# Attention tiles taken in pairs, score products on two row halves of TensorE, and a sorting network whose runs all rise

## The diff under test

Both attentions take tiles in pairs (16 steps in place of 32). The query of a whole sequence (512 columns) is made by one product and stands in `yst` twice, on partitions 0 to 63 and 64 to 127; the scores of the pair's two tiles are two products, one from each half of the rows, into two banks. For that the dense attention's `xT_2` is written on both halves by the turn (two copies per block), and the bucket attention's keys are made on 128 partitions. `prob`, `probT` are indexed by the tile in its pair, the outputs of a pair go to two column ranges of one bank, and ScalarE's order in the dense attention becomes: copy of the turned tile u of pair i, exponential of tile u of pair i+1. VectorE does two sort stages right after a pair's maxima and 23 spread over the 16 steps; in the bucket attention its instructions take two tiles at once, apart from the first addition. In the sorting network every run rises: the first stage of each size compares with the mirrored partner (a reversed operand), and every stage is two instructions on 1024 elements.

```diff
-        yst = sb("yst", [D, 2, P])
+        yst = big[:, 2048:3072].rearrange("p (a n) -> p a n", a=2)
...
@@ -229,6 +230,7 @@
             return sums[i][:, (first - off) * SC:(end - off) * SC]
         UP = (0, 1, 4, 5)
+        SCORES = ((0, 1), (4, 5))
...
                 size, m = SORT[n]
                 cur, nxt = (key_a, key_b) if n % 2 == 0 else (key_b, key_a)
-                both = size < EC
-                x, y = (v.rearrange("p (n r k u m) -> p n r k u m", r=2 if both else 1, u=2, m=m,
-                                    k=size // (2 * m)) for v in (cur, nxt))
-                for r in range(2 if both else 1):
-                    lo, hi = x[:, :, r, :, 0, :], x[:, :, r, :, 1, :]
-                    ops = (ALU.min, ALU.max) if r == 0 else (ALU.max, ALU.min)
-                    dve.tensor_tensor(y[:, :, r, :, 0, :], lo, hi, ops[0])
-                    ins = dve.tensor_tensor(y[:, :, r, :, 1, :], lo, hi, ops[1])
-                seq_(ins)
+                x, y = (v.rearrange("p (k u m) -> p k u m", u=2, m=m) for v in (cur, nxt))
+                lo, hi = x[:, :, 0, :], x[:, :, 1, :]
+                lo2, hi2 = (lo[:, :, ::-1], hi[:, :, ::-1]) if 2 * m == size and m > 1 else (lo, hi)
+                dve.tensor_tensor(y[:, :, 0, :], lo, hi2, ALU.min)
+                seq_(dve.tensor_tensor(y[:, :, 1, :], hi, lo2, ALU.max))
...
             dve.memset(flags[:, 1:2], 0.0).then_inc(sem("xn_ready"), 1)
             sort_stages(TURNING)
-            def att_add(it):
-                a = it % 2
-                dve.wait_ge(sem("prob_ready"), it + 1)
-                seq_(dve.reciprocal(mx[:, a, 3:4], mx[:, a, 2:3]))
-                dve.wait_ge(sem("att_out"), it + 1)
-                dve.scalar_tensor_tensor(out=h[:, it, :], in0=bank[4 + a][:, 0:D], scalar=mx[:, a, 3:4],
-                                         in1=h[:, it, :], op0=ALU.mult, op1=ALU.add).then_inc(sem("att_added"), 1)
-
-            for it in range(T):
-                a = it % 2
-
-                dve.wait_ge(sem("scores_ready"), it + 1)
-                seq_(dve.tensor_reduce(mx[:, a, 0:1], bank[a][:, :], AX, ALU.max))
-                dve.tensor_scalar(mx[:, a, 1:2], mx[:, a, 0:1], -float(D) ** -0.5, None, ALU.mult)\
+            def att_add(i):
+
+                a = i % 2
+                dve.wait_ge(sem("prob_ready"), 2 * i + 2)
+                seq_(dve.reciprocal(mx[:, a, 3, :], mx[:, a, 2, :]))
+                dve.wait_ge(sem("att_out"), i + 1)
+                for u in range(2):
+                    ins = dve.scalar_tensor_tensor(out=h[:, 2 * i + u, :], in0=bank[7][:, u * D:(u + 1) * D],
+                                                   scalar=mx[:, a, 3, u:u + 1], in1=h[:, 2 * i + u, :],
+                                                   op0=ALU.mult, op1=ALU.add)
+                ins.then_inc(sem("att_added"), 1)
+
+            PAIRS = T // 2
+            for i in range(PAIRS):
+                a = i % 2
+                for u in range(2):
+                    dve.wait_ge(sem("scores_ready"), 2 * i + u + 1)
+                    ins = dve.tensor_reduce(mx[:, a, 0, u:u + 1], bank[SCORES[a][u]][:, :], AX, ALU.max)
+                seq_(ins)
+                dve.tensor_scalar(mx[:, a, 1, :], mx[:, a, 0, :], -float(D) ** -0.5, None, ALU.mult)\
                    .then_inc(sem("max_ready"), 1)
-                sort_stages(1)
-                if it >= 1:
-                    att_add(it - 1)
-
-                sort_stages((it + 1) * LEFT // T - it * LEFT // T)
-            att_add(T - 1)
-            dve.wait_ge(sem("att_added"), T)
+                sort_stages(2)
+                if i >= 1:
+                    att_add(i - 1)
+
+                sort_stages((i + 1) * LEFT // PAIRS - i * LEFT // PAIRS)
+            att_add(PAIRS - 1)
+            dve.wait_ge(sem("att_added"), PAIRS)
...
-            seq_(dve.tensor_copy(kT, bank[3][0:D, 0:S * M]))
+            seq_(dve.tensor_copy(kT, bank[3][:, 0:S * M]))
             for s in range(S):
-                dve.tensor_tensor(k_bd[:, s], kT[:, s * M:(s + 1) * M].unsqueeze(1).broadcast_to([D, AH, M]),
+                dve.tensor_tensor(k_bd[:, s], kT[:, s * M:(s + 1) * M].unsqueeze(1).broadcast_to([P, AH, M]),
...
             dve.wait_ge(sem("kv_made"), S)
             dve.memset(flags[:, 9:10], 0.0).then_inc(sem("kv_ready"), 1)
-            def lsh_shift(it, a, b):
-
-                s3 = score[:, a, :].rearrange("p (h m) -> p h m", h=AH)
-                dve.wait_ge(sem("lsh_scores"), it + 1)
-                dve.tensor_tensor(s3, bank[a][:, 0:AH * M].rearrange("p (h m) -> p h m", h=AH),
-                                  counts[:, bass.ds(b * M, M)].unsqueeze(1).broadcast_to([P, AH, M]), ALU.add)\
-                   .then_inc(sem("lsh_shift_step"), 1)
-                dve.wait_ge(sem("lsh_shift_step"), 2 * it + 1)
+            def lsh_shift(i):
+
+                a, b = i % 2, i // 2
+                s3 = score[:, a, :].rearrange("p (h m) -> p h m", m=M)
+                for u in range(2):
+                    dve.wait_ge(sem("lsh_scores"), 2 * i + u + 1)
+                    ins = dve.tensor_tensor(s3[:, u * AH:(u + 1) * AH, :],
+                                            bank[SCORES[a][u]][:, 0:AH * M].rearrange("p (h m) -> p h m", h=AH),
+                                            counts[:, b * M:(b + 1) * M].unsqueeze(1).broadcast_to([P, AH, M]), ALU.add)
+                ins.then_inc(sem("lsh_shift_step"), 1)
+                dve.wait_ge(sem("lsh_shift_step"), 2 * i + 1)
                 dve.tensor_reduce(head_st[:, a, 0, :], s3, AX, ALU.max).then_inc(sem("lsh_shift_step"), 1)
-                dve.wait_ge(sem("lsh_shift_step"), 2 * it + 2)
...
             act.activation(w_g[:, :], bank[6][0:D, 0:2 * D], ACT.Copy).then_inc(sem("g_ready"), 1)
             layer_norm(xn[:, :, :])
-            turn(False)
-            def y_copy(it, a):
-                act.wait_ge(sem("y_psum"), it + 1)
-                act.activation(yst[:, a, :], bank[6 + a][0:D, 0:P], ACT.Copy).then_inc(sem("y_ready"), 1)
-
-            y_copy(0, 0)
-            for b in range(S):
-                for q in range(TB):
-                    a = q % 2
-                    it = TB * b + q
-
-                    y_copy(it + 1, 1 - a)
-                    act.wait_ge(sem("max_ready"), it + 1)
-                    act.activation(prob[:, a, :], bank[a][:, :], ACT.Exp, bias=mx[:, a, 1:2],
-                                   scale=float(D) ** -0.5, accum_out=mx[:, a, 2:3]).then_inc(sem("prob_ready"), 1)
-                    act.wait_ge(sem("probT_psum"), it + 1)
-                    act.activation(probT[:, a, :], bank[2 + a][:, :], ACT.Copy).then_inc(sem("probT_ready"), 1)
+            turn()
+            def y_copy(b):
+                act.wait_ge(sem("y_psum"), b + 1)
+                act.activation(yst[:, b % 2, :], bank[6][:, :], ACT.Copy).then_inc(sem("y_ready"), 1)
+
+            def att_exp(i, u):
+                a = i % 2
+                act.wait_ge(sem("max_ready"), i + 1)
+                act.activation(prob[:, u, :], bank[SCORES[a][u]][:, :], ACT.Exp, bias=mx[:, a, 1, u:u + 1],
+                               scale=float(D) ** -0.5, accum_out=mx[:, a, 2, u:u + 1]).then_inc(sem("prob_ready"), 1)
+
+            y_copy(0)
+            att_exp(0, 0)
+            att_exp(0, 1)
+            for i in range(T // 2):
+                if i % 2 == 0 and i // 2 + 1 < S:
+                    y_copy(i // 2 + 1)
+                for u in range(2):
+                    act.wait_ge(sem("probT_psum"), 2 * i + u + 1)
+                    act.activation(probT[:, u, :], bank[2 + u][:, :], ACT.Copy).then_inc(sem("probT_ready"), 1)
+                    if i + 1 < T // 2:
+                        att_exp(i + 1, u)
             layer_norm(xn[:, :, :])
             turn()
...
-            def lq_copy(it, a):
-                act.wait_ge(sem("lq_psum"), it + 1)
-                act.activation(yst[:, a, :], bank[6 + a][0:D, 0:P], ACT.Copy).then_inc(sem("lq_ready"), 1)
-
-            lq_copy(0, 0)
-            for b in range(S):
-                for q in range(TB):
-                    a = q % 2
-                    it = TB * b + q
-                    lq_copy(it + 1, 1 - a)
-                    act.wait_ge(sem("lsh_shifted"), it + 1)
-                    act.activation(score[:, a, :], score[:, a, :], ACT.Exp, scale=float(DH) ** -0.5)\
-                       .then_inc(sem("lsh_exp"), 1)
-                    act.wait_ge(sem("lshT_psum"), it + 1)
-                    act.activation(scoreT[:, a, :], bank[2 + a][:, 0:2 * P], ACT.Copy).then_inc(sem("lshT"), 1)
+            def lq_copy(b):
+                act.wait_ge(sem("lq_psum"), b + 1)
+                act.activation(yst[:, b % 2, :], bank[6][:, :], ACT.Copy).then_inc(sem("lq_ready"), 1)
+
+            lq_copy(0)
+            for i in range(T // 2):
+                a = i % 2
+                if i % 2 == 0 and i // 2 + 1 < S:
+                    lq_copy(i // 2 + 1)
```

(231 more changed lines are left out.)

32 lines of the change are left out of this document (15 added, 17 removed).

## The computation

```python
# dense attention of layer 0, for each sequence; x is (8, 512, 64)
q = x @ Wq.T ; k = x @ Wk.T
out = softmax(q @ k.T * 64**-0.5) @ x
# graph layer of layer 0: 262144 edges; segment_max / segment_sum over the edges of each
# target node, repeated edges counted as often as they stand in the list

# bucket attention of layer 1: 8 heads of width 8, M = 32 bucket keys per sequence
pooled = einsum('bnf,bhni->bhif', x_, one_hot(buckets)) / (count + 1e-20)
k, v = split(pooled.reshape(B, 32, 64) @ kv_w)
attn = softmax(where(count >= 1, q @ k.T * 8**-0.5, -max))     # (8, 8 heads, 512, 32)
x = x + attn @ v
```

## The kernel as it stood

| what | value |
|---|---|
| time, median of 3 runs | 1136.6 us (1132.89 to 1137.58) |
| profiled execution, its own time | 1133.61 us |
| span of that execution | 1131.9 us |
| busy: TensorE, VectorE, ScalarE | 79%, 68%, 33% |
| 140 to 260 us (dense attention): TensorE busy, VectorE busy, granted clock | 120.0 us, 113.5 us, 0.50 |
| 730 to 780 us (bucket attention): the same | 50.0 us, 31.9 us, 0.50 |
| dense attention: first query product to last addition | 87.78 to 271.62 us |
| bucket attention: first query product to last addition | 705.80 to 821.80 us |
| copy of one turned block of 512 columns by ScalarE (64 x 512) | 0.59 us |
| 64-row products of the perceptrons on two row halves: 320 records | mean 645 ns each, 90.6 us together |

### Profiler output for the unedited kernel

How to read it: one execution, slowest core, us unless ns; L and a number is a source line. 1 busy time by engine, 2 the same in 40 slices (tenths; PEclk the granted TensorE clock), 3 DMA queues, 4 the chain that set the end, 5 groups by cost and what they waited for, 6 DMA issues and landing times.

```text
span 1131.9 us, 12656 instructions
## 1 busy us (share of the span) xinstructions
PE 899.4 (79%) x4619; PEld 626.0 (55%) x4622; DVE 768.3 (68%) x1464; ACT 368.5 (33%) x755; POOL 181.3 (16%) x233
## 2 busy tenths in 40 slices
PE   0959999995739889997289075999939459999997
PEld 0745666664627665666157064566616337777775
DVE  3969999999949999985668924666652454444443
ACT  0124222222345444442134210322243314444442
POOL 2000000000067777777000000000000000000000
PEclk9656555555559999988589555555559559999998
DMA  6300000000031000011000000000000000000001
GB/s 199 55 0 1 1 1 1 0 1 0 2 20 9 8 9 9 9 9 8 1 1 1 0 1 1 0 1 1 0 0 1 0 1 1 1 1 1 1 1 38
DMA packets 32204, 11.08 MB, mean 10 GB/s; under 512 B 27218, under 2 KB 31634, under 8 KB 31762
## 3 DMA queue, kind: packets, MB, share of 16 engines
q1 hardware_dynamic: 27026, 8.64, 3.7%
q0 software_dynamic: 5120, 1.65, 2.0%
HBM read 8.77 MB, written 1.51 MB: 9 GB/s over the span
## 4 chain that ended last, share of the span: by engine, by line
PE 61%; POOL 16%; DVE 13%; issue 6%; ACT 2%; DMA 1%; DVEq 0%; POOLq 0%; ACTq 0%
PE bank L1173 38%; PE bank L1410 15%; POOL arena L386 9%; POOL x L386 5%; PE bank L1232 3%; PE bank L1184 2%; PE bank L1463 2%; DVE tmp L451 1%; DVE stat L446 1%; DVE stat L455 1%; DVE xn L461 1%; DMA tab_src<-src_rows 1%; ACT xT L1035 1%; ACT xT L1034 1%; DVE arena L507 0%
## 5 line engine op out<-in xcount | busy, mean ns | idle before, releaser
L1410 PEld LDWEIGHTS bank<-w,spread 128*128 128x128 f32 x1280 | 148.8, 191 | 62.2 <-DVE mout L901 52.6
L1410 PE MATMUL bank<-w,spread 128*128 128x64 f32 x1280 | 159.6, 278 | 2.9 <-ACT spread L1135 2.7
L1135 ACT ACTIVATE spread<-bank,b 128x512 f32<-128x512 f32 x160 | 100.9, 683 | 130.5 <-PE bank L1173 130.4
L901 DVE TENSOR_TENSOR mout<-bank,b_all 128x256 f32<-128x256 f32 x96 | 40.7, 424 | 110.1 <-PE bank L1410 109.7
L386 POOL DMA_INDIRECT arena<-tab_src,e_idx x104 | 109.9, 1056 | 31.7 <-issue 31.7
L1173 PE MATMUL bank<-xT,w 64*128 64x512 f32 x320 | 90.6, 645 | 0.0
L506 DVE TENSOR_TENSOR arena<-arena 128x512 f32<-128x512 f32 (+1 forms) x121 | 89.4, 739 | 0.4
L507 DVE TENSOR_TENSOR arena<-arena 128x512 f32<-128x512 f32 (+1 forms) x121 | 89.5, 740 | 0.0
L1347 PE MATMUL bank<-spread 128*128 128x320 f32 (+10 forms) x240 | 68.0, 443 | 14.6 <-DVE spread L812 14.6
L386 POOL DMA_INDIRECT x<-tab_src,e_idx x56 | 61.9, 1105 | 24.1 <-issue 16.8
L1173 PE MATMUL bank<-xT,yst 64*128 64x512 f32 x64 | 64.9, 1115 | 0.7 <-ACT yst L1056 0.7
(11 more groups left out here) (306 smaller groups left out, 1539.9 us busy)
## 6 DMA issues: line engine op xcount, KB each, us to landing
spread<-in_x SPq DMA_DIRECT2D x1, 2048.0 KB
e_idx<-in_L_ffn_edge_index SPq DMA_DIRECT2D x1, 2048.0 KB, 11.5
arena<-tab_src,e_idx POOLq DMA_INDIRECT x104, 2.7
w<-in_L_ffn_W SPq DMA_DIRECT2D x3, 512.0 KB, 7.8
out_h<-h SPq DMA_DIRECT2D x1, 1024.0 KB, 6.2
x<-tab_src,e_idx POOLq DMA_INDIRECT x56, 2.4
w<-in_L_ffn_W SPq DMA_DIRECT2D x3, 128.0 KB, 8.5
tab_src<-src_rows SPq DMA_DIRECT2D x1, 320.0 KB, 7.2
```

The source lines that it names most:

```text
L1135: act.activation(hid[:, g % 4, :], bank[UP[g % 4]][:, :], ACT.Gelu, bias=b1[:, s:s + 1])\
L1410: ins = pe.matmul(o[:, t * D:(t + 1) * D], hid[:, g % 4, t * P:(t + 1) * P], w2[:, s, :], start=(k == 0 and t == 0), stop=(k == HB - 1), s ...
```

## Timing with the edit

New time over old: 0.9623, so faster.

The kernel takes 1093.38 us (median of 4 runs, 1088.71 to 1095.17) against 1136.56 us, a ratio of 0.9623 with a 95% interval of 0.9598 to 0.9647: 43.2 us less. The profiled execution took 1088.71 us with a span of 1086.9 us (1131.9 before).

| stage | before | after | difference |
|---|---|---|---|
| dense attention, with its later start after the turn (87.78 to 92.17 us) | ended at 271.62 us | ended at 263.87 us | -7.8 |
| bucket attention | 116.0 us (705.80 to 821.80) | 81.6 us (695.83 to 777.4) | -34.4 |
| everything else | | | -2.8 |

The account below looks back on a forecast made before the run. TensorE at half clock was taken to set the pace where the change acts, VectorE leading the dense attention afterwards. Bucket attention -20 us and dense attention about 0 gave 1116 us, range 1105 to 1129 us.

Parts of the forecast that it names:

- the pair's sum of 5.6 us: Bucket attention: a pair of tiles falls from 7.1 to about 5.6 us on TensorE; sixteen pairs save 24 us.
- Half a query: Bucket attention: one 512-column query of some 2.0 us, serving a whole sequence, replaces four of 0.79 us.
- The price of the scores: Bucket attention: two tiles' scores side by side cost about 1.2 us a pair, where they cost two times 1.2.
- TensorE sets the pace in this stage: Bucket attention: TensorE paces a pair at about 5.6 us; VectorE needs some 3.9 us of it.
- A longer first and last step: Bucket attention: the longer first and last steps give back 3 to 4 us, leaving net -20 us.
- net about 0 forecast: Dense attention: 10 us saved by the pairs, against some 4 us for the turn and 6 us at start and end.
- VectorE would lead after the change: Dense attention: TensorE's pair falls from 11.4 to about 9 us, but VectorE then leads with 10.8 us.
- The longer turn: Dense attention: the turn makes sixteen copies of 0.59 us in place of eight, some 4 us longer.
- the longer first and last steps: Dense attention: a pair's first query, copy and scores and the last output add 6 us.
- the pair's 10.8 us: Dense attention: VectorE's pair, with sort 8.2, maxima and additions 2.1, waits some 0.5; against 11.4 us it saves 10 us.
- The rival: Both attentions: row halves run one after the other, bucket pair 6.8 us, bucket gain nothing, near 1143 us; slower given 0.06.
- What the sorting network brought: Dense attention: four instructions of 684 ns become two of 1218, overlapping to 2.5 and 2.4 us a stage; little saved.

## Looking back

### Why the prediction was right about what sets the pace and wrong about the sizes

The forecast was 1116 us, 20 us less than before, with 1105 to 1129 as its range; measured were 1093.4 us, 43.2 less and below the range.

**The main cause of the gain is the bucket attention.** With it alone changed the kernel took 1102.1 us, 34.6 us below the 1136.7 of before in the same series, and its stage went from 116.0 to 81.6 us. The granted clock was 0.50 in the stage in both kernels. Two things make the gain up. With both tiles' scores on one row half the stage took 94.3 us, so that the row halves are 12.7 us. The other 21.7 us came with the pairs, and they match the price of changing between 64-row products (query, scores) and 128-row ones (outputs, transposes): a tile made two such changes there and back, a pair makes one where two tiles made four. One more there and back per pair, put in with the same columns, lengthened a pair from 4.76 to 5.25 us, and three times 0.49 us over 16 pairs is an estimate of 23.5 us. That the three removed changes cost as much as the one put in was not run; in the steady steps it fits, as a pair fell by 2.31 us, of which 0.84 are the row halves and 1.47 are left. More groups without a change of rows cost nothing (2.65 us for outputs and transposes taken by turns, against 2.75 one after the other), nor did more waits that are already met (the stage stayed at 81.6 us). The Trainium skill, on the page TensorEngine Tiling (Array Packing), section Tiling Modes, says that changing the tiling mode drains the engine. The trace agrees in part: the weight port stood idle for 0.65 us ahead of the transposes that follow 64-row products and for 0.33 us ahead of the 64-row scores that follow transposes. It stood idle neither between outputs and transposes nor ahead of a query that followed the outputs, though the latter is a change of rows too. How the 0.49 us come out of these gaps is open.

**The step that failed for the bucket stage** was the pair's sum of 5.6 us, for 4.76 measured. It took off what the scores and the single query save and left the rest of the old pair as it was, so that it put what fewer changes of rows save at nothing. A tile of the kernel before, timeline, with its next query at 743.16 us and its next scores at 744.93 us:

```profile
742.55 0.69 PE L1463 MATMUL bank<-ident,arena 128*128 128x128 f32 x2
...
743.89 1.11 PE L1173 MATMUL bank<-arena 128*128 128x64 f32 x4
```

From start to start the transposes took 0.61 us a tile and the outputs 1.04, so 1.2 and 2.1 us for two tiles, where a pair took 0.99 and 1.76. The old slots contained the changes of rows, which the pairing takes away. Half a query was put at 1.0 us where 0.85 was measured (1.69 us of a query in front of the scores). The sum leaned to the high side as well: 1.2 for the scores and 1.0 for half a query with these 2.1 and 1.2 make 5.5 us, and the durations that the forecast itself took off the 7.1 us make 5.3. The price of the scores was right (1.2 us forecast, 1.16 measured), though only 0.84 of the 1.14 us that they lost came from the row halves, and that TensorE sets the pace in this stage was right too. A longer first and last step should have given back 3 to 4 us; 16 pairs saved 37 us and the stage 34.4, so it was 2 to 3.

**Dense attention, net about 0 forecast, -7.8 us measured.** That VectorE would lead after the change was right. With both tiles' dense scores on one row half, 1.6 us a pair longer on TensorE, the stage lost under 8 of 26 us, and with the old sorting network, on VectorE alone, it lost 4.3 us. The longer turn was right as well: the stage began 4.4 us later, for the 4 forecast. So were the longer first and last steps: beyond 16 pairs of 10.24 us the stage took 7.9 us, where before it took 1.4 us beyond 32 tiles of 5.70, so 6.4 us more, for the 6 forecast. The term that was off is the pair's 10.8 us: 10.24 were measured, 9 us less over 16 pairs, and that covers the difference. VectorE waited 0.23 us a pair for the output products (3.7 us in all), not 0.5: they had been put at the pace of before (1.97 us a tile busy), and took 3.47 us for a pair from start to start. The rest is VectorE's own work, about 10.0 us a pair by these numbers, not 10.3.

**The rival did not occur**: it had the two row halves run one after the other, which would have ended near 1143 us. In the bucket attention two tiles' scores took 1.16 us on two halves and 2.00 us on one.

What the sorting network brought is small, as forecast: four instructions of 512 elements and two of 1024 overlap to nearly the same time; putting the old network back lengthened the dense attention by 4.3 us and the kernel by 2.8. The mirrored (reversed) operand cost nothing: an instruction on 1024 elements took 1.22 us with it and without.

### What to carry to other kernels

When products of different row counts alternate in a loop, price the order of the loop as well as its products: put those of the same row count next to each other, and take two tiles a step so that each change serves both. Do not carry a slot's time from the old loop to the new one without asking what stood next to it. Where two engines are nearly equal, a gain on the one that leads ends at the other's time; the stage in which one engine alone sets the pace pays in full.

### What the runs showed of the hardware

A change from 128-row to 64-row products and back cost 0.49 us a step at half clock, with idle time of up to 0.33 us ahead of the first weight load on the way to 64 rows and 0.65 us on the way back. Two groups more of the same row count cost nothing, and neither did waits that were already met.

In the dense attention the granted clock was higher after the change, when TensorE had waits. Before, TensorE was busy for all of the 120 us from 140 to 260 us at a granted clock of 0.50 throughout, 1.2 GHz. After the change, windows of the same stretch (us, then busy us and records of PE, PEld, DVE, ACT, POOL, then the clock, the DMA share and GB/s):

```profile
140.00:200.00 60.00, 44.78 (x168) 32.15 (x167) 58.19 (x75) 14.26 (x34) 0.00 (x0) 0.60 0.00 1
200.00:260.00 60.00, 40.33 (x164) 32.74 (x165) 57.56 (x75) 16.76 (x39) 0.00 (x0) 0.59 0.00 0
```

Shorter windows earlier in the stage show the two levels. From 98 to 101 us, with TensorE busy throughout on query, scores and transposes, the clock rises (0.88 over this stretch). From 101 to 104 us it is 1.00, 2.4 GHz. From 104 to 108 us, without a product, it falls (0.69), and from 108 us it is 0.50 again:

```profile
98.00:101.00 3.00, 3.00 (x15) 1.42 (x13) 2.93 (x5) 2.37 (x6) 0.00 (x0) 0.88 0.00 0
101.00:104.00 3.00, 0.85 (x4) 0.02 (x2) 2.97 (x3) 0.06 (x1) 0.00 (x0) 1.00 0.02 5
104.00:108.00 4.00, 0.00 (x0) 0.00 (x0) 3.93 (x6) 0.78 (x3) 0.00 (x0) 0.69 0.00 0
108.00:112.00 4.00, 3.47 (x16) 3.47 (x17) 3.93 (x5) 1.15 (x3) 0.00 (x0) 0.50 0.00 0
```

At the higher level a pair's scores took 1.13 us in place of 2.08:

```profile
100.72 1.13 PE L1182 MATMUL bank<-xT,spread 64*128 64x512 f32 x4
```

The Trainium skill, page TensorE: Matmul & The Clock Gate, section What's actually happening, says that activity releases the throttle; here the stretch from 140 to 260 us before, in which TensorE showed no gap, stayed at the lower level, so busy time in the profile alone did not tell the level. Why it stayed there was not tried.
